# Second product of a feed-forward block placed two tiles behind the first, and the output bias a tile later

### Which function is being tuned?

```python
x = _layernorm(x + attn(x, qkv_w, qkv_b, out_w, out_b), axis=-1)
h = layernorm(x, ln1_w, ln1_b)
h = bitlinear(h, w1, b1)            # 1024 -> 4096
h = jax.nn.gelu(h, approximate=False)
h = layernorm(h, ln2_w, ln2_b)
out = bitlinear(h, w2, b2)          # 4096 -> 1024
x = _layernorm(x + out, axis=-1)

def bitlinear(x, w, b):             # act_quant_fake, by row:
    # scale = 127 / max(|x|);  round(x * scale) / scale
    # weight_quant_fake: scale = 1 / mean(|w|); clip(round(w * scale), -1, 1) / scale
    return einsum('btd,hd->bth', act_quant_fake(x), weight_quant_fake(w)) + b
```

### What does the change do?

TensorE's order becomes f1(t) and then f2(t-2), with the first tiles written out. On ScalarE, all GELUs and squares of tile t+1 come before the rounding passes of tile t. `gelu` gains a wait for the transposing DMA of the tile that used its buffer before. VectorE's `output` moves to the end of the loop body, and `final` to one tile later; the output scale G2 gets four columns. GpSimd adds the output bias of tile t+3 (was t+4) after the first norm of tile t, and issues the broadcast loads of ln2w, ln2b, ln1w, ln1b after tile 12 (was 9).

```diff
@@ gpsimd
                 first_norm(t)
                 if t in (2, 13):
                     power()
-                if t + 4 < NTIL:
-                    out_bias(t + 4)
-                if t == 9:
+                if 0 < t < NTIL - 3:
+                    out_bias(t + 3)
+                if t == 12:
                     e.wait_ge(sem["av_pe"], NSTEP)
                     for d, r in ((ln2w_d, ln2w), (ln2b_d, ln2b)):
...
             for t in range(NTIL):
-                if t > 0:
-                    final(t - 1)
+                if t > 1:
+                    final(t - 2)
                 if t + 2 < NTIL:
                     power()
                 if t + 1 < NTIL:
                     power()
-                    with_b2(t + 1)
+                if t > 0:
+                    with_b2(t)
+            final(NTIL - 2)
             final(NTIL - 1)
@@ tensor
-            for t in range(NTIL):
-                if t + 1 < NTIL:
-                    for i in range(4):
-                        f1(t + 1, i)
+            def second_product(t):
                 for k in range(8):
                     f2(t, k)
-                    if k == 6 and t + 2 < NTIL:
-                        t1(t + 2, 0)
-                        t1(t + 2, 1)
+                    if k == 6 and 0 < t < NTIL - 3:
+                        t1(t + 3, 0)
+                        t1(t + 3, 1)
+
+            for i in range(4):
+                f1(1, i)
+            t1(2, 0)
+            t1(2, 1)
+            f1(2, 0)
+            f1(2, 1)
+            second_product(0)
+            f1(2, 2)
+            f1(2, 3)
+            t1(3, 0)
+            t1(3, 1)
+            for t in range(3, NTIL):
+                for i in range(4):
+                    f1(t, i)
+                second_product(t - 2)
+            second_product(NTIL - 2)
+            second_product(NTIL - 1)
@@ scalar
                 e.wait_ge(sem["b1_dve"], n + 1)
                 if n == 4:
                     e.wait_ge(sem["fl_pe"], NSUM)
+                if t >= 2:
+                    e.wait_ge(sem[f"d_q{i}"], 16 * (t - 1))
...
-                rounded(t, 0)
-                rounded(t, 1)
-                shifted(t, 0)
-                shifted(t, 1)
                 if more and t > 0:
-                    gelu(t + 1, 0)
-                rounded(t, 2)
-                if more and t > 0:
-                    square(t + 1, 0)
-                rounded(t, 3)
-                if more and t > 0:
-                    gelu(t + 1, 1)
-                shifted(t, 2)
-                if more and t > 0:
-                    square(t + 1, 1)
-                shifted(t, 3)
-                if more:
-                    gelu(t + 1, 2)
-                    square(t + 1, 2)
-                    gelu(t + 1, 3)
-                    square(t + 1, 3)
-                if t + 2 < NTIL:
+                    for i in range(4):
+                        gelu(t + 1, i)
+                        square(t + 1, i)
+                if t == 1:
+                    t1(3, 0)
+                    t1(3, 1)
+                for i in range(0, 4, 2):
+                    rounded(t, i)
+                    rounded(t, i + 1)
+                    shifted(t, i)
+                    shifted(t, i + 1)
+                if more and t == 0:
+                    for i in range(2, 4):
+                        gelu(1, i)
+                        square(1, i)
+                if t + 2 < NTIL and t != 1:
                     t1(t + 2, 0)
                     t1(t + 2, 1)
@@ vector
             def side(t):
-                if t > 0:
-                    yield from final(t - 1, kept)
+                if t > 1:
+                    yield from final(t - 2, kept)
                 if t + 2 < NTIL:
                     yield from front(t + 2, kept)
...
                     for i in range(4):
                         sums(t + 1, i)
-                        if i == 0 and t > 0:
-                            output(t - 1)
...
                 if t + 1 < NTIL:
                     for _ in second(t + 1):
                         pass
-                if t + 2 >= NTIL:
-                    output(t)
+                if t > 0:
+                    output(t - 1)
+            for _ in final(NTIL - 2, kept):
+                pass
+            output(NTIL - 1)
             for _ in final(NTIL - 1, kept):
                 pass
```

More of the change, by code:

```diff
@@ L290, in build_program @@
     BST, A1M, A1S, VE, RS, A1D, ZERO, MV = 18, 30, 31, 32, 40, 48, 50, 100
-    GS, GQ, G1, G2, NEG, QI = 64, 72, 80, 92, 94, 96
+    GS, GQ, G1, G2, NEG, QI = 64, 72, 80, 116, 94, 96
     def x1_ap(t, c0=0, c1=E):
@@ L1052, in second @@
                 ready()
-                e.tensor_scalar(col(G2 + b), col(G1 + 9), col(WSC + 1), None, ALU.mult)
+                e.tensor_scalar(col(G2 + t % 4), col(G1 + 9), col(WSC + 1), None, ALU.mult)
                 e.reciprocal(col(QI + b), col(G1 + 9)).then_inc(sem["sc_dve"], 1)
@@ L1062, in output @@
                 e.wait_ge(sem["f2_pe"], 4 * t + 4)
-                e.scalar_tensor_tensor(xr[t % 3][:, :], psA[:, :], col(G2 + t % 2), x1b[:, :], ALU.mult,
+                e.scalar_tensor_tensor(xr[t % 3][:, :], psA[:, :], col(G2 + t % 4), x1b[:, :], ALU.mult,
                                        ALU.add).then_inc(sem["fo_dve"], 1)
```

### What does the profiler show before the change?

One profiled execution on the slowest core, in us unless ns is written; L12 is line 12 of the kernel. 1 busy time (PEld: TensorE's weight loads), 2 busy tenths in 40 slices (PEclk: granted clock), 3 DMA queues, 4 the chain that ended last, 5 costly groups with the idle time before them and its releaser, 6 DMA issues.

```text
span 1379.8 us, 29848 instructions; the slowest of 8 cores (1366.9 to 1379.8 us)
## 1 busy us (share of the span) xinstructions
PE 1227.9 (89%) x9988; PEld 603.7 (44%) x9988; DVE 822.1 (60%) x1141; ACT 830.1 (60%) x1074; POOL 195.7 (14%) x311
## 2 busy tenths in 40 slices
PE   4989999999999999999998893699999899999974
PEld 1445455555555555555544441244444344444432
DVE  1332246767656565555614453877888888888862
ACT  0145667878778788888886420365555566655542
POOL 3000000000000000000113453211111121111111
PEclk9999999999999999999998897799999999999996
DMA  9920226847645347445643335122211122222112
GB/s 137 165 68 1 47 76 186 255 147 234 162 123 162 93 135 170 139 135 156 160 116 138 138 124 105 28 48 64 47 46 47 47 56 52 56 67 47 46 47 61
DMA packets 107101, 142.55 MB, mean 103 GB/s; under 512 B 72400, under 2 KB 80592, under 8 KB 104528
## 3 DMA queue, kind: packets, MB, share of 16 engines
q1 hardware_dynamic: 101856, 118.62, 30.4%
q0 software_dynamic: 4960, 19.92, 9.0%
q10 hardware_dynamic: 144, 2.10, 0.4%
HBM read 126.99 MB, written 16.78 MB: 104 GB/s over the span
## 4 chain that ended last, share of the span: by engine, by line
PE 52%; DVE 19%; issue 10%; ACT 8%; DMA 6%; POOL 3%; DVEq 0%; POOLq 0%; ACTq 0%; SPq 0%
PE pf L566 15%; PE psS L630 12%; PE psA L654 9%; PE pf L579 8%; PE psA L720 4%; DVE absp L1048 4%; DMA xr<-xq 4%; ACT gt L802 3%; ACT sqj L809 2%; DVE gt L1043 2%; DVE gt L1045 2%; DMA xT<-xt 2%; PE psS L701 2%; DVE gt L1041 2%; DVE hp L1016 1%
## 5 line engine op out<-in xcount | busy, mean ns | idle before, releaser
L765 ACT ACTIVATE ptb<-psS 128x1024 bf16<-128x1024 f32 (+7 forms) x640 | 540.8, 875 | 205.7 <-PE psS L636 82.2
L654 PEld LDWEIGHTS psA<-vv,ptb 128*128 128x128 bf16 x4352 | 212.1, 98 | 125.9 <-issue 20.8
L566 PE MATMUL pf<-xT,wkq_s 128*128 128x512 bf16 x768 | 245.4, 395 | 22.2 <-POOL st L415 13.5
L701 PE MATMUL psS<-w1s,q1T 128*128 128x512 fp8e4 x1024 | 232.4, 384 | 32.6 <-DVE hp L1016 31.6
L720 PE MATMUL psA<-w2s,q2T 128*128 128x512 fp8e4 x1024 | 231.3, 385 | 22.5 <-DMA q2T<-q2b 22.5
L630 PE MATMUL psS<-qT,kT 64*128 64x512 bf16 (+7 forms) x1280 | 227.7, 351 | 20.1 <-ACT ptb L765 15.7
L654 PE MATMUL psA<-vv,ptb 128*128 128x65 bf16 x4352 | 234.9, 194 | 6.6 <-DVE an L999 5.8
L701 PEld LDWEIGHTS psS<-w1s,q1T 128*128 128x128 bf16 x1024 | 99.2, 99 | 162.7 <-issue 51.4
L720 PEld LDWEIGHTS psA<-w2s,q2T 128*128 128x128 bf16 x1024 | 100.8, 99 | 144.5 <-issue 30.5
L786 ACT ACTIVATE q<-gt,absp 128x1024 f16<-128x1024 bf16 x64 | 71.1, 1137 | 121.4 <-DVE absp L1054 121.4
L579 PE MATMUL pf<-wv_s,xT 128*128 128x512 bf16 x512 | 138.9, 389 | 5.5 <-DVE vv L923 2.9
(11 more groups left out here) (93 smaller groups left out, 1059.4 us busy)
## 6 DMA issues: line engine op xcount, KB each, us to landing
stage<-w1t SPq DMA_DIRECT2D x64, 512.0 KB, 4.9
stage<-w2t SPq DMA_DIRECT2D x64, 512.0 KB, 5.2
wspill<-tern SPq DMA_DIRECT2D x64, 128.0 KB, 2.3
xr<-xq SPq DMA_DIRECT2D x16, 512.0 KB, 4.3
out<-xr SPq DMA_DIRECT2D x16, 512.0 KB, 2.9
xT<-xt POOLq DMA_DIRECT2D x7, 1024.0 KB, 43.1
w1s<-wspill SPq DMA_DIRECT2D x4, 1024.0 KB, 7.1
w2s<-wspill SPq DMA_DIRECT2D x4, 1024.0 KB, 6.2
```

The lines of the kernel that those rows point to most:

```text
L566: i = e.matmul(bank[:, :], wkq[:, o:o + 128], x, start=(ec == 0), stop=(ec == EC - 1))
L654: i = e.matmul(psA[:, h * 512 + c * 65:h * 512 + (c + 1) * 65], ptb[:, po:po + 128], vv[:, vo + 65 * h:vo + 65 * (h + 1)], start=(kb == 0 ...
L701: r = e.matmul(psS[i % 2][:, nn * 512:(nn + 1) * 512], q1T0[:, k * 128:(k + 1) * 128] if t == 0 else q1T[:, (t % 2) * E + k * 128:(t % 2) ...
L765: i = e.activation(bass.AP(ptb, (g % 3) * 1024 + noff(g), [[3 * 1024, 128], [512, 2], [1, w]]), bass.AP(psS[g % 2], noff(g), [[1024, 128], ...
```

### How long did it take before?

| what | value |
| --- | --- |
| time, median of 3 (lowest to highest) | 1382.37 us (1381.23 to 1384.23) |
| the profiled execution, its time and span | 1381.39 us, 1379.8 us |
| busy: TensorE, VectorE, ScalarE, GpSimd | 89%, 60%, 60%, 14% |
| spans of the 8 cores | 1366.9 to 1379.8 us |
| granted TensorE clock, mean of the slowest core | 0.962 |
| first products of tiles 1 to 15 (L701), busy / idle before | 216.8 us / 32.6 us |
| second products (L720), busy / idle before | 231.3 us / 22.5 us |
| 1160 to 1190 us: TensorE, VectorE, ScalarE busy | 27.66, 24.62, 17.68 us of 30 |

### What was predicted before the run?

Neither stretch bound by TensorE alone: GpSimd's residual wait holds the seam, VectorE's closed chain the loop. 17 + 26 + 14 - 7 - 20 = 30 us, shaded to 28, gave 1354 us, range 1340 to 1370.

### Faster or slower?

Change in run time: -3.1%.

| what | before | after |
| --- | --- | --- |
| time, median (lowest to highest) | 1382.37 us (1381.23 to 1384.23) | 1338.16 us (1337.74 to 1342.26), 4 runs |
| ratio, 95% interval | | 0.9685 (0.9658 to 0.9712) |
| profiled execution, span of its slowest core | 1379.8 us | 1336.5 us |
| mean span of the 8 cores, and their spread | 1372.9 us, 12.9 us | 1333.3 us, 6.3 us |

The kernel is about 44 us faster. The pages show the gain in the chain that ended last (first line before, second after): half TensorE before, 82% now, with ScalarE fallen from 8% to 2%.

What follows compares the result with a forecast made beforehand.

Steps and rivals of the forecast that it cites:

- the seam: Between out-projection and feed-forward part: issuing the broadcasts after tile 12 makes the rest run some 17 us earlier.
- the 12 tiles of the loop: Feed-forward loop: without VectorE's waits for squares, 2.1 us less per tile for 12 tiles, 26 us saved.
- the fill of the pipeline: Feed-forward start: first products of tiles 2 and 3 wait for input, about 20 us lost, partly at lower clock.
- the end: Last two second products each wait for VectorE to empty psA, about 7 us together.
- its sum from 30 to 28 us: Whole kernel: the terms sum to 30 us saved, which the prediction shaded to 28.
- one residual load: Seam: GpSimd waits 14.56 us for one residual tile, whose load queues behind the second norm's weight broadcasts.
- TensorE's two idle times: Seam: TensorE idles 10.04 and 10.89 us after GpSimd's wait; their 20.9 us is the basis of the seam's gain.
- 4 us for a later wait: Seam: second norm of tile 0 will wait for the later broadcasts, about 4 us off the 20.9 us.
- 28.6 us for the new tile: Feed-forward loop: VectorE needs about 28.2 us and TensorE 28.3, almost balanced, so 28.6 us taken per tile.
- The 28.3 us that it gave TensorE: Feed-forward loop: TensorE waits 2.4 us for VectorE in each tile and needs 28.3 us.
- the wait of 14.3 us for q2T: Before the last second product: the 14.3 us part of TensorE's q2T wait goes, counted as 14 us saved.
- The strongest way to end slower: Loop: delayed second products lengthen VectorE's chain, 32 us per tile, fill 25 us, seam waits stay, near 1400 us; slower 0.03.

### Why was the prediction right or wrong?

The prediction was 1354 us, with a range of 1340 to 1370; measured were 1338.16 us, below the range. It had the direction, both places and the signs of all terms, but it undersized the two large gains.

The main cause of the gain is two unrelated waits, and the runs show each one by itself. The first is GpSimd's wait for residual loads in the seam between the out-projection and the feed-forward part: 62.3 us before, 4.5 us after. With GpSimd's two edits alone (each tile's output bias added one tile later after its residual load is requested, broadcast loads of the second norm's weights after tile 12) the kernel took 1357.7 us against 1380.8. The second is VectorE's wait for ScalarE's squares in the feed-forward loop, 2.5 us in each tile of 30.73 us, after which a tile takes 28.1 us. With all the rest of the change alone the kernel took 1359.7 us.

Where the 16 us between 1354 and 1338 lie, as means of the 8 cores: the seam gave 20.3 us for the predicted 17, the 12 tiles of the loop 31.8 for 26, the fill of the pipeline cost 21 for 20, the end gave 7.3 for 7. The prediction also lowered its sum from 30 to 28 us without a reason, and 1.2 us came ahead of the seam, where no edit acts. That makes 39.6 us on the mean core. The slowest core gained 43.3 us, as the cores came closer together.

**The seam, predicted 17 us, is the first miss, in its size and in its reason.** The prediction put the stall down to one residual load that queues behind the broadcasts of the second norm's weights. Moving only the broadcasts brought 6.8 us. Moving only the output bias from tile t+4 to tile t+3 brought 19.6 us. GpSimd works in the order of its list, and before the change each bias waited for a load that could only be issued once the norm just ahead of it had freed the buffer. It waited 62.3 us in 13 pieces between 700 and 870 us. Each norm stood behind such a wait, and in nine of twelve steps the norms followed each other at 8.3 to 9.6 us; the other three took longer. With the bias one tile further behind the request, the load has landed by the time GpSimd comes to it: 4.5 us in one wait. (Waits of GpSimd, before and then after.)

```profile
POOL xr L467 <- DMA xr<-xq: 62.3, 13, 14.6
...
POOL xr L467 <- DMA xr<-xq: 4.5, 1, 4.5
```

The later bias stood in the diff, but the prediction gave it no price. It also counted TensorE's two idle times only (20.9 us, of which 5.9 remain on the slowest core after), where the whole chain of norms ahead of them had been late. And it took off 4 us for a later wait of tile 0's second norm for the broadcasts, which did not come: the second of the two loads it needs landed at 847.0 us (issued at 830.74, 16.3 us to landing), and that norm started at 849.81, 0.80 us behind GpSimd's power, as it does in every tile. Without that deduction the term would have been 20.9 us and close to the measured 20.3, by luck, as its reason would have been the same.

```profile
849.81 2.62 DVE L1055 TENSOR_SCALAR gt<-gt,absp,st 128x2048 bf16<-128x2048 bf16 x1 [0.80 <-POOL st L462]
```

The stretch from the first norm of tile 0 to the feed-forward part fell by 20.3 us on the mean core.

**The loop, predicted 26 us, is the second miss, in its size alone.** The reason held. VectorE's closed chain, with 1.53 and 0.99 us of waits for squares, set the tile's 30.73 us: with ScalarE's order put back in the kernel after, those waits returned and the tile took 30.8 us. But the prediction took 28.6 us for the new tile, with some friction between two nearly equal engines. The trace has next to none: most tiles take 28.08 us without a gap on TensorE, and 12 of them 337.3 us. 12 tiles times 0.5 us are the missing 6 us. The 28.3 us that it gave TensorE was 0.25 us too much as well. It was the old tile less the idle time shown before TensorE's matmuls, and a wait delays their starts by more than that. Before the change, with a clock of 1.00:

```profile
1155.51 7.07 PE L701 MATMUL psS<-w1s,q1T 128*128 128x512 fp8e4 x32
1164.07 3.61 PE L701 MATMUL psS<-w1s,q1T 128*128 128x512 fp8e4 x16 [1.50 <-DVE hp L1016]
1168.53 3.61 PE L701 MATMUL psS<-w1s,q1T 128*128 128x512 fp8e4 x16 [0.84 <-DVE hp L1016]
```

From 1155.51 to 1164.07 are 8.56 us, where 32 matmuls of a gapless stretch need 6.90 (13.81 us for 64, from start to start). So 1.66 us were lost where 1.50 are shown as idle, and behind the next wait 1.01 where 0.84 are shown. A row's length holds the end of its last matmul, which in a gapless stretch lies under the start of the next one (after the change, 1178.49 plus 13.98 is 1192.47, and the next row starts at 1192.31). Two waits in each tile make 0.3 us. The floor was better built from the gapless stretches themselves: 13.81 us for the first product, the same for the second, and 0.45 us for the transposes, 28.07 us.

The Trainium skill's page "TensorE: Matmul & The Clock Gate" ("Wait — 56ns, not 53.3ns?") gives 215.7 ns from start to start for 512 columns at the full clock; the trace agrees, with 13.81 us / 64 = 215.8 ns.

**The fill and the end were right.** The prediction had said that the first products of tiles 2 and 3, now ahead of the next second product, would wait for their inputs and cost 20 us. The fill costs 7.2 us (mean of the cores) and one second product of 14 us that is still owed, 21 us in all, with waits of 9.8, 3.8, 2.7, 1.8 and 6.7 us where the first product of tile 2 and then tile 3 wait for their inputs. At the end the wait of 14.3 us for q2T is gone, and the last two second products wait 5.40 and 1.54 us for VectorE to empty psA, 6.9 us where 7 were said:

```profile
1276.73 13.98 PE L722 MATMUL psA<-w2s,q2T 128*128 128x512 fp8e4 x64
1296.11 16.05 PE L722 MATMUL psA<-w2s,q2T 128*128 128x512 fp8e4 x64 [5.40 <-DVE xr L1077]
1313.70 13.97 PE L722 MATMUL psA<-w2s,q2T 128*128 128x512 fp8e4 x64 [1.54 <-DVE xr L1077]
```

**The strongest way to end slower**, delayed second products that make VectorE's chain longer, 32 us per tile, **did not occur**, but its neighbour exists: with ScalarE's new order and the second product left one tile behind, the kernel took 1509 us. Rounding tile t behind the squares of tile t+1 makes q2T, the second product's input, 10.5 us late for a product that comes next. Placed two tiles behind, the product has a whole tile of slack for it. So in the loop the order removes the wait, and the distance makes room for the order. The distance with the old order, on top of GpSimd's two edits, cost 13.7 us.

Of the 23.1 us of GpSimd's two edits, 20 are seen in the seam's stretch itself, and the smaller spread of the cores accounts for the other 3. Why the spread shrank was not traced to an event.

### What carries over to other kernels?

Where an engine in a closed cycle waits briefly for a result that another engine has put behind work of an earlier tile, move that work back and pay with one more tile of distance to its consumer; here the order alone cost 128 us and the distance alone 13.7. On an engine that works through a list in order, put an operation on freshly requested data one turn later than the request, so that other work covers the load. For the size of such a gain take the new period from gapless stretches of the engine that will then bind, from start to start, not from the old period less its idle time, and add up an engine's waits over all tiles before laying a stall on the one long wait at its end.

### What did the runs show that was not expected?

- A residual load of 512 KB that was in flight together with the broadcasts took 14.35 us to land (829.56 to 843.91, in the chain of before), where its neighbour in the same chain took 3.66 us. The Trainium skill's page "DMA: Bandwidth & Descriptors" ("Queues, rings and completion order") says that each DMA engine takes turns between the queues that it has work for, by packets. The trace agrees so far: the residual is on SyncE's queue and the broadcasts are on GpSimd's, and it was slowed and not shut out. Issued after all four broadcasts, it landed ahead of three of them (at 844.5, 845.3 and 847.0 us, from their issues and times to landing). The prediction's word "queues behind" was too strong.
- All 8 cores keep the full clock (granted 1.00) in the gapless loop, with TensorE 199.97 us busy of 200:

```profile
1000.00:1200.00 200.00, 199.97 (x969) 92.20 (x968) 178.82 (x268) 130.81 (x186) 36.93 (x43) 1.00 0.27 56
```

  (a stretch of the slowest core after: busy time of TensorE, its weight loads, VectorE, ScalarE, GpSimd, then granted clock, DMA share, GB/s). In the same 200 us VectorE is busy 178.82 us, and its whole-tile reductions follow each other at 28.08 and 28.26 us (1037.00, 1065.08, 1093.34), as TensorE's tiles do. So the next gain in this loop probably needs less work on both; no run shows it.
